# A mixture-of-experts vision layer: the first expert product turned round, with w1's columns as weights

## The chip, the cores and the metric

The kernel runs on one core of one Trainium2 chip. The metric is the device time of one execution in microseconds (us). Engines are called by the names of the profile: PE is TensorE's matmul stream and PEld its weight loads, DVE is VectorE, ACT is ScalarE, POOL is GpSimd, SP is SyncE, which only issues transfers here.

## The reference, cut to what matters

```
h = patches @ W.T + b                      # 64 images, 37 tokens of 192 each: 2368 tokens
h = h + attention(layernorm(h))            # 12 heads of 64, causal in each image
x = layernorm(h)
gate = softmax(x @ gate_w + gate_b); topk_probs, topk_idx = top_k(gate, 2)   # 8 experts
mid = gelu(einsum('nc,ech->neh', x, w1) + b1)          # 192 -> 768
out = einsum('neh,ehc->nec', mid, w2) + b2             # 768 -> 192
h = h + sum over the two chosen experts of topk_probs * out
```

All data is fp32. Counted from the reference with its inputs, the 4736 pairs of a token and an expert fill 40 tiles of at most 128 rows of one expert.

## The kernel before

Tokens are taken three images (111 rows) at a time, so there are NT = 22 token tiles, in NIT = 11 pairs. A first stage embeds them, a second one goes over the pairs with the attention, the gate and the routing; rows that are routed are written by indirect transfers (L454) into `queue` in device memory, a region for each expert. A third stage, the subject here, goes over NTILE = 44 tiles of up to 128 rows of one expert. Which expert a tile has stands in `exptab`, filled at run time. The first NEARLY = 12 tiles are written out one by one and begin while the last token tiles are still in the attention; the other 32 run in a loop of eight rounds of four (U = 4). 40 of the 44 tiles hold real rows with these inputs; the last four are padding and have their own place in the order.

For tile t, every engine has its program in an order written out by hand:

- SP loads the rows (`load_rows`, L381, into `xq`) once `scale` of tile t-4 has been done.
- PE turns them (`turn_rows`, L1339 and L1340) into PSUM bank 0. DVE splits them in `rows_in` (L1002 to L1007): a high part (xh0, xh1) and a low part (xl0, xhl), since the first product is made in fp32r, in parts that are summed.
- PE makes the first product in `up`: rows are the weights of the array, and 384 columns of w1 stream past, in two halves (banks 1 and 2) of five products each: high by high, high by low, low by high, the last 64 features high, and the last 64 with the bias rows (L1356 to L1360). w1 lies in SBUF for all experts in a high and a low part; the column start is a register value that holds the expert.
- ACT makes the gelu of both halves into `hid` (L634).
- `hid` has rows as partitions, so PE turns it in six transposes (`turn_hidden`, L1366) into banks 3 and 4, and DVE (L1012, four of them) and ACT (L639, two) copy the result into `hidt`.
- PE makes the second product in `down`, six plain fp32 products of 192 columns (L1381, two records each).
- DVE adds b2 (`add_bias`, L1022), ACT multiplies by the gate's share (`scale`, L644), and POOL adds the rows to the output by an indirect transfer (`add_rows`, L502). For most tiles POOL waits until the addition of two tiles before has landed; in the first 12 tiles, where the expert changes, and in the padding tiles it waits for the one just before.

PE's order in a loop round is `turn_hidden(t)`, `turn_rows(t+2)`, `up(t+1)`, `down(t)`. DVE's is `hidden_out(t)`, `rows_in(t+2)`, `add_bias(t)`. ACT's is `hidden_out(t)`, `gelu(t+1)`, `scale(t)`.

The high and low parts of w1 are made during the attention: 16 copies on ACT (`high_a`, `high_b`) and 16 subtractions on DVE (`low_a`, `low_b`). The first 128 rows of w1 overwrite `xpar` and `resid` when these are no longer needed, and are loaded late (L373); the last 64 rows are loaded twice (L367). The bias goes through a small tensor in device memory.

Of the kernel before, what the change touches and what calls it, by code (L numbers as in the profile page):

```python
# [6 lines left out]
def vit_tower_kernel(nc, xt, row_bias, bo_rows, tok_wt, w_qkv, b_qkv, w_o, gate_w, gate_b,  # L7
# [11 lines left out]
    fp32, bf16 = mybir.dt.float32, mybir.dt.bfloat16  # L19
# [12 lines left out]
    E, F = b1.shape  # L32
# [24 lines left out]
    b1_split = nc.dram_tensor("b1_split", [2, E * F], fp32).ap()  # L57
# [3 lines left out]
    with ctx:  # L61
# [22 lines left out]

        XP = 4 * NPAD
        EF = E * F
        with nc.sbuf_tensor("xpar", [P, XP], fp32) as xpar, nc.sbuf_tensor("resid", [P, NT * D], fp32) as resid:
            pass
        w1as = sb("w1as", [P, XP + NT * D])
# [8 lines left out]
        w1a = w1as[:, 0:EF].rearrange("p (e f) -> p e f", e=E)  # L98
        w1al = w1as[:, :].bitcast(fp32r)[:, 0:EF]
        w1ah = w1as[:, :].bitcast(fp32r)[:, EF:2 * EF]  # L100
        assert 2 * EF <= XP + NT * D


        with nc.sbuf_tensor("wb", [P, 2 * EF], fp32) as wb:
            pass
        w1bs = sb("w1bs", [P, 2 * EF])
# [23 lines left out]
        assert at <= 2 * EF  # L130
        w1b = w1bs[:, 0:EF].rearrange("p (e f) -> p e f", e=E)
        w1bl = w1bs[:, :].bitcast(fp32r)[0:D1 + 2, 0:EF]
        w1bh = w1bs[:, :].bitcast(fp32r)[:, EF:2 * EF]

# [21 lines left out]
        with ExitStack() as cb:  # L156
# [16 lines left out]
            xh0 = [sbb(f"xh0{u}", [P, P], fp32r) for u in range(2)]  # L173
            xl0 = [sbb(f"xl0{u}", [P, P], fp32r) for u in range(2)]
            xhl = [sbb(f"xhl{u}", [P, P], fp32r) for u in range(2)]
            xh1 = [sbb(f"xh1{u}", [D1 + 2, P], fp32r) for u in range(2)]
            hid = sbb("hid", [P, F])
            hidt = sbb("hidt", [P, KH, P])
            sbb("qk_rest", [P, HC * 2 * W2T - 8 * P - 2 * F])
# [40 lines left out]
            b1r = sbb("b1r", [P, EF // P])  # L220
            b1hl = sbb("b1hl", [P, 2, EF // P])
# [31 lines left out]
            ld_b1, b1_ready, b1_w, b1_in = semb("ld_b1"), semb("b1_ready"), semb("b1_w"), semb("b1_in")  # L253
            ld_w1a, ld_w1b = semb("ld_w1a"), semb("ld_w1b")
# [20 lines left out]
            hia_done, hib_done = semb("hia_done"), semb("hib_done")  # L275
            link_c = semb("link_c")
            xt_full, xt_ready = semb("xt_full"), semb("xt_ready")
            h_full, gelu_done = semb("h_full"), semb("gelu_done")
            ht_full, ht_dve, ht_act = semb("ht_full"), semb("ht_dve"), semb("ht_act")
# [35 lines left out]
            def _(sp):  # L315
# [38 lines left out]
                sp.dma_start(b1r[:, :], b1.rearrange("e f -> (e f)").rearrange("(p n) -> p n", p=P)).then_inc(ld_b1, 16)  # L354
                sp.wait_ge(pads, 1)
                sp.dma_start(acc[NTOK:NTOK + P, :], padrow[:, 0:D]).then_inc(w_acc0, 16)
                sp.wait_ge(b1_ready, 1)
                for m in range(2):
                    sp.dma_start(b1_split[m, :].rearrange("(p n) -> p n", p=P), b1hl[:, m, :]).then_inc(b1_w, 16)
# [14 lines left out]
                sp.wait_ge(b1_w, 32)  # L374
                sp.wait_ge(hib_done, E)
                sp.dma_start(w1b[D1:D1 + 2, :, :].rearrange("a e f -> a (e f)"), b1_split[:, :]).then_inc(b1_in, 16)
# [181 lines left out]
            def _(act):  # L558
# [60 lines left out]
                def high_b(e):  # L619
                    act.wait_ge(ld_w1b, 32)  # L620
                    nc.scalar.copy(w1bh[:, e * F:(e + 1) * F], w1b[:, e, :]).then_inc(hib_done, 1)

                def high_a(e, tiles, residuals=0):

                    act.wait_ge(ld_w1a, 16)
                    act.wait_ge(v_full, 2 * tiles)
                    if residuals:
                        act.wait_ge(h2_done, residuals)
                    nc.scalar.copy(w1ah[:, e * F:(e + 1) * F], w1a[:, e, :]).then_inc(hia_done, 1)
# [7 lines left out]
                def hidden_out(t):  # L637
                    act.wait_ge(ht_full, t * 2 + 2)
                    nc.scalar.copy(hidt[:, 4:KH, :], bank[4][:, 0:(KH - 4) * P]).then_inc(ht_act, 1)  # L639
# [27 lines left out]
                for i in range(LASTP):  # L667
# [22 lines left out]
                    if 1 <= i <= 4:  # L690
                        high_b(2 * i - 2)
                        high_b(2 * i - 1)
# [8 lines left out]
                    if i == 7:  # L701
                        high_a(5, 16, 6)
                        high_a(6, 16, 10)
                        high_a(0, 16)
                    if i == 8:
                        high_a(7, 16, 14)
                        high_a(1, 18)
                    if i == 9:
                        high_a(2, 20)
                v_evac(NT - 1)  # L710
                act.dma_start(w2s[:, W2E:E, :, :], w2[:, W2E:E, :, :]).then_inc(ld_w2, 16)
                high_a(3, NT)
                high_a(4, NT, 2)
# [6 lines left out]
                gelu(0)  # L720
                x2_evac(LASTP - 1)
                hidden_out(0)
                for g in range(NG):
                    pt_evac(NT - 1, g)
                gelu(1)
# [4 lines left out]
                hidden_out(1)  # L730
                gelu(2)
                scale(1, 1)
                hidden_out(2)
                x2_evac(LASTP)
                row_copies(LASTP)
                gelu(3)
                scale(2, 2)
                for t in range(3, NEARLY):
                    hidden_out(t)
                    gelu(t + 1)  # L740
                    scale(t, t % U)

                def body(i, more=True):
                    for u in range(U):
                        hidden_out(i * U + u)
                        if u < U - 1 or more:
                            gelu(i * U + (u + 1))
                        scale(i * U + u, u)
# [6 lines left out]
            def _(dve):  # L755
# [154 lines left out]
                def low_b(e):  # L910
                    dve.wait_ge(hib_done, e + 1)
                    nc.vector.tensor_tensor(w1bl[0:D1, e * F:(e + 1) * F], w1b[0:D1, e, :],
                                            w1bh[0:D1, e * F:(e + 1) * F].bitcast(fp32), ALU.subtract)

                HIGH_A = (5, 6, 0, 7, 1, 2, 3, 4)

                def low_a(n):
                    e = HIGH_A[n]
                    dve.wait_ge(hia_done, n + 1)
                    nc.vector.tensor_tensor(w1al[:, e * F:(e + 1) * F], w1a[:, e, :],  # L920
                                            w1ah[:, e * F:(e + 1) * F].bitcast(fp32), ALU.subtract)

# [75 lines left out]

                def rows_in(t, u):
                    v = u % 2  # L1000
                    dve.wait_ge(xt_full, t + 1)
                    nc.vector.tensor_copy(xh0[v][:, :], bank[0][:, 0:P])  # L1002
                    nc.vector.tensor_copy(xh1[v][0:D1, :], bank[0][0:D1, P:2 * P]).then_inc(link_c, 1)
                    nc.vector.tensor_copy(xhl[v][0:D1, :], bank[0][0:D1, P:2 * P]).then_inc(link_c, 1)
                    dve.wait_ge(link_c, t * 2 + 2)
                    nc.vector.tensor_tensor(xl0[v][:, :], bank[0][:, 0:P], xh0[v][:, :].bitcast(fp32), ALU.subtract)
                    nc.vector.tensor_tensor(xhl[v][D1:P, :], bank[0][0:D1, P:2 * P], xh1[v][0:D1, :].bitcast(fp32),  # L1007
                                            ALU.subtract).then_inc(xt_ready, 1)

                def hidden_out(t):  # L1010
                    dve.wait_ge(ht_full, t * 2 + 1)
                    nc.vector.tensor_copy(hidt[:, 0:4, :], bank[3][:, 0:4 * P]).then_inc(ht_dve, 1)  # L1012
# [49 lines left out]
                for i in range(LASTP):  # L1062
                    t0, t1 = 2 * i, 2 * i + 1
                    sub_max(t1)
                    if i == 0:
                        dve.wait_ge(ld_bo, 16)
                        residual(0)
                        residual(1)
                        dve.wait_ge(ld_b1, 16)
                        link(nc.vector.tensor_copy(b1hl[:, 0, :].bitcast(fp32r), b1r[:, :]))  # L1070
                        nc.vector.tensor_tensor(b1hl[:, 1, :].bitcast(fp32r), b1r[:, :], b1hl[:, 0, :],
                                                ALU.subtract).then_inc(b1_ready, 1)
# [7 lines left out]
                    if 2 <= i <= 5:  # L1080
                        low_b(2 * i - 4)
# [4 lines left out]
                    if i >= 8:  # L1086
                        for n in range(2) if i == 8 else range(3, 5):
                            low_a(n)
# [484 lines left out]
```

## Time and profile before

| what | value |
|---|---|
| median of 3 runs | 553.36 us (553.31 to 553.46) |
| the profiled execution's own time | 553.32 us |
| its span, first to last instruction | 551.5 us |
| mean granted TensorE clock | 0.994 |
| PE / DVE / ACT / POOL busy | 530.9 / 374.8 / 244.4 / 181.3 us |

The busy time of an engine counts records that overlap once. A matmul record lasts longer than the distance to the next one, so the cost of a kind of matmul is read from start to start, not from its length. All times of rows are on the clock of the span.

### The profile page before, as it was taken

Reading aid. Unit: us, or ns where it says so; the run is one execution under the profiler, and the core shown is the slowest. Engines: PE = TensorE matmul, PEld = TensorE weight load, DVE = VectorE, ACT = ScalarE, POOL = GpSimd, SP = SyncE. Lnnn points to the kernel's source line nnn. Section 1 sums busy time; section 2 is a strip of 40 time slices with the busy share of each in tenths; the row PEclk is TensorE's granted clock in tenths of the full one; section 3 lists DMA queues with packets and bytes.
Section 4 is the critical chain, followed back from the end, with each engine's and each line's share of the span. In section 5 each row is a group of like instructions: output and inputs, shape, how many; then the busy total and the mean of one; then the engine's idle time right before and its main releaser. Section 6 shows DMA issues by size and latency. Waiting matters only on the chain.

```text
span 551.5 us, 13332 instructions
## 1 busy us (share of the span) xinstructions
PE 530.9 (96%) x4355; PEld 509.7 (92%) x4356; DVE 374.8 (68%) x1115; ACT 244.4 (44%) x555; POOL 181.3 (33%) x211
## 2 busy tenths in 40 slices
PE   8999999999999999999999989999999999999991
PEld 7999989999999999999999978889999999999991
DVE  4895888687888888697797995675555555555540
ACT  1453355656556555545655653223333333333330
POOL 6332100041415233241415234753333333333332
PEclk9999999999999999999999999999999999999997
DMA  8881047010101010170105521343333232233221
GB/s 325 203 306 59 1 90 151 7 31 16 34 7 33 9 32 23 25 257 12 34 7 153 225 78 32 70 94 48 47 45 43 42 44 43 40 46 43 43 29 16
DMA packets 26799, 39.18 MB, mean 71 GB/s; under 512 B 7772, under 2 KB 23418, under 8 KB 25978
## 3 DMA queue, kind: packets, MB, share of 16 engines
q1 hardware_dynamic: 14206, 25.13, 15.7%
q0 software_dynamic: 11968, 8.09, 11.0%
q10 hardware_dynamic: 576, 5.31, 2.6%
q8 instruction: 31, 0.51, 0.4%
q14 instruction: 18, 0.15, 0.1%
HBM read 27.55 MB, written 10.88 MB: 70 GB/s over the span
## 4 chain that ended last, share of the span: by engine, by line
PE 79%; DVE 11%; DMA 3%; issue 2%; ACT 2%; POOL 1%; DVEq 0%; POOLq 0%; SPq 0%; ACTq 0%
PE bank L1381 14%; PE bank L1208 12%; PE bank L1184 7%; PE bank L1302 6%; PE bank L1224 5%; PE bank L1366 4%; PE bank L1287 4%; PE bank L1243 4%; PE bank L1275 4%; PE bank L1356 3%; PE bank L1358 3%; PE bank L1357 2%; PE bank L1360 2%; PE bank L1359 2%; PE bank L1236 1%
## 5 line engine op out<-in xcount | busy, mean ns | idle before, releaser
L502 POOL DMA_INDIRECT out<-yout,idx x44 | 68.1, 1548 | 121.3 <-ACT yout L644 85.2
L1381 PE MATMUL bank<-w2s,hidt 128*128 x528 | 93.6, 327 | 1.3 <-ACT hidt L639 0.8
L1381 PEld LDWEIGHTS bank<-w2s,hidt 128*128 128x128 f32 x528 | 87.1, 190 | 2.4 <-issue 1.8
L454 POOL DMA_INDIRECT queue<-xr,sli x44 | 63.1, 1433 | 66.2 <-issue 63.5
L1208 PE MATMUL bank<-xpar,wpq 128*128 128x222 f32 (+1 forms) x660 | 83.1, 279 | 1.0 <-issue 0.8
L1208 PEld LDWEIGHTS bank<-xpar,wpq 128*128 128x128 f32 (+1 forms) x660 | 76.8, 191 | 2.6 <-issue 1.1
L1022 DVE TENSOR_TENSOR ysum<-bank,b2s 128x192 f32<-128x192 f32 x44 | 15.7, 357 | 77.5 <-PE bank L1381 77.3
L634 ACT ACTIVATE hid<-bank 128x384 f32<-128x384 f32 x88 | 38.4, 488 | 64.3 <-PE bank L1360 64.3
L583 ACT COPY qk<-bank 128x444 f32<-128x444 f32 x66 | 34.9, 529 | 50.1 <-PE bank L1208 49.9
L644 ACT ACTIVATE yout<-ysum,xq 128x192 f32<-128x192 f32 x44 | 20.1, 456 | 76.7 <-DVE ysum L1022 76.7
L1184 PE MATMUL bank<-wb 128*111 128x192 f32 x264 | 47.2, 329 | 0.8 <-DMA wb<-in_tok_wt 0.8
L1302 PE MATMUL bank<-wo,zt 128*111 128x192 f32 x264 | 46.6, 326 | 0.8 <-ACT zt L603 0.8
L1224 PE MATMUL bank<-wpv,xpar 128*111 128x384 f32 (+1 forms) x220 | 43.9, 345 | 0.0
L1184 PEld LDWEIGHTS bank<-wb 128*111 128x111 f32 x264 | 42.3, 178 | 1.7 <-DMA wb<-in_tok_wt 1.2
L1302 PEld LDWEIGHTS bank<-wo,zt 128*111 128x111 f32 x264 | 41.9, 176 | 1.1 <-ACT zt L603 1.1
L1224 PEld LDWEIGHTS bank<-wpv,xpar 128*111 128x111 f32 (+1 forms) x220 | 36.5, 174 | 1.5
L593 ACT ACTIVATE pr<-pr 111x1332 f32<-111x1332 f32 x22 | 29.0, 1316 | 19.8 <-DVE pr L819 16.1
L846 DVE TENSOR_REDUCE rinv<-pr 111x12 f32<-111x1332 f32 x22 | 33.8, 1536 | 4.3 <-ACT pr L593 4.3
L1356 PE MATMUL bank<-w1as,xh 128*128 x88 | 33.9, 385 | 3.0 <-issue 2.2
L814 DVE TENSOR_REDUCE mx<-bank 111x4 f32<-111x444 f32 x63 | 35.0, 610 | 2.0 <-PE bank L1243 1.8
L1366 PE MATMUL bank<-ident,hid 128*128 128x128 f32 x264 | 36.0, 273 | 0.0
L598 ACT COPY pt<-bank 111x444 f32<-111x444 f32 x66 | 32.6, 529 | 7.1 <-PE bank L1275 7.1
(203 smaller groups left out, 1028.2 us busy)
## 6 DMA issues: line engine op xcount, KB each, us to landing
wb<-in_xt SPq DMA_DIRECT2D x10, 666.0 KB, 7.0
xq<-queue SPq DMA_DIRECT2D x44, 97.0 KB, 1.9
w1bs<-in_w SPq DMA_DIRECT2D x2, 1536.0 KB, 14.7
w1as<-in_w SPq DMA_DIRECT2D x1, 3072.0 KB, 10.9
w2s<-in_w ACTq DMA_DIRECT2D x1, 2880.0 KB, 10.4
out<-h SPq DMA_DIRECT2D x21, 83.2 KB
w2s<-in_w ACTq DMA_DIRECT2D x1, 1728.0 KB, 6.5
wb<-in_w_qkv SPq DMA_DIRECT2D x1, 1152.0 KB, 10.0
```

The costliest lines, as they stand in the source:

```text
L454: nc.gpsimd.indirect_dma_start(out=queue[:, :], out_offset=bass.IndirectOffsetOnAxis(sli[p][0:rows, c:c + 1], 0), in_=xr[p][0:rows, j, k, ...
L502: nc.gpsimd.indirect_dma_start(out=acc[:, :], out_offset=bass.IndirectOffsetOnAxis(idx[u][:, :], 0), in_=yout[u][:, :], in_offset=None, bo ...
L583: nc.scalar.copy(qk[:, c, :, :].rearrange("p a t -> p (a t)"), bank[c % 2][:, 0:2 * W2T]).then_inc(qk_out, 1)
L634: last = nc.scalar.activation(hid[:, n * F // 2:(n + 1) * F // 2], bank[1 + n][:, 0:F // 2], ACT.Gelu)
L814: last = nc.vector.reduce_max(mx[j][:, g * HB:(g + 1) * HB], sv, AX.X)
L1184: last = mm(bank[emb_bank(t)][0:TT, 0:D], xin[n % NX][:, k, j * TT:(j + 1) * TT], wtok[:, k, :], start=(k == 0), stop=(k == KF - 1))
L1208: last = mm(bank[b][:, n * W2T:(n + 1) * W2T], wpq[0:rows, w, cols], xp[0:rows, i, x, :], start=(m == 0), stop=(m == len(STEPS) - 1))
L1224: last = mm(bank[b][0:TT, 0:HD // 2], xp[0:rows, i, x, j * TT:(j + 1) * TT], wpv[0:rows, w, cols], start=(m == 0), stop=(m == len(STEPS) - 1))
L1302: last = mm(bank[o_bank(t)][0:TT, 0:D], zt[j][:, c, :], wo[:, c, :], start=(c == 0), stop=(c == HC - 1))
L1356: mm(o, xh0[v][:, :], w1ah[:, cols], start=True, stop=False)
L1366: last = nc.tensor.transpose(bank[3 + k // 4][:, (k % 4) * P:(k % 4 + 1) * P], hid[:, k * P:(k + 1) * P], ident[:, :])
L1381: last = mm(bank[y_bank(t)][:, 0:D], hidt[:, k, :], w2_f[:, bass.ds(e * (KH * D) + k * D, D)], start=(k == 0), stop=(k == KH - 1))
```

## The change

The first product is turned round. Chunks of 128 columns of w1 are the weights now and the rows stream past, so that the product comes out with the hidden units as partitions, which is what `down` needs; `turn_hidden`, `hidden_out` and `hid` are gone. Everything is plain fp32: no split of w1, none of the rows, no bias rows. The low 64 rows of w1 lie in the upper half of the partitions for even chunks and in the lower half for odd ones, and the rows' last 64 features are copied into both halves. The bias is a column beside the chunks, and gelu adds it. Each expert's w1 (1158 values in a partition) is copied by DVE to one of two fixed places ahead of its tile. Two PSUM banks and one `hidt` are there for each of two tiles in turn.

```diff
+        W1N = F + F // 2 + KH
+        w1x = sb("w1x", [P, E, W1N])
+        w1f = [sb(f"w1f{v}", [P, W1N]) for v in range(2)]
...
# SP
-                for r in range(2):
-                    sp.dma_start(w1b[r * D1:(r + 1) * D1, :, :], w1[P:D, :, :]).then_inc(ld_w1b, 16)
+                sp.dma_start(w1x[:, :, 0:F], w1[0:P, :, :]).then_inc(ld_w1, 16)
+                low = w1[P:D, :, :].rearrange("d e (p r f) -> d e p r f", r=2, f=P)
                 for r in range(2):
+                    for p in range(KH // 2):
+                        sp.dma_start(w1x[r * D1:(r + 1) * D1, :, F + p * P:F + (p + 1) * P], low[:, :, p, r, :]).then_inc(ld_w1, 16)
+                sp.dma_start(w1x[:, :, F + F // 2:W1N], b1[:, :, :]).then_inc(ld_w1, 16)
                 for t in range(18):
                     store_h2(t)
-                    if t == 12:
-
-                        sp.wait_ge(v_full, 28)
-                        sp.dma_start(w1a[:, :, :], w1[0:P, :, :]).then_inc(ld_w1a, 16)
...
# ACT
-                def gelu(t):
+                def gelu(t, u):
+                    v = u % 2
                     act.wait_ge(h_full, t + 1)
-                    for n in range(2):
-                        last = nc.scalar.activation(hid[:, n * F // 2:(n + 1) * F // 2], bank[1 + n][:, 0:F // 2], ACT.Gelu)
+                    if not isinstance(t, int) or t >= 2:
+                        act.wait_ge(y_full, t - 1)
+                    for c in range(KH):
+                        last = nc.scalar.activation(hidt[v][:, c, :], bank[1 + 2 * v + c % 2][:, c // 2 * P:(c // 2 + 1) * P], ACT.Gelu,
+                                                    bias=w1f[v][:, F + F // 2 + c:F + F // 2 + c + 1])
...
# DVE
+                def w1_in(t, u):
+                    e = dve.value_load(exptab[0:1, t:t + 1] if isinstance(t, int) else exptab[0:1, bass.ds(t, 1)],
+                                       min_val=0, max_val=E - 1)
+                    if not isinstance(t, int) or t >= 2:
+                        dve.wait_ge(gelu_done, t)
+                    nc.vector.tensor_copy(w1f[u % 2][:, :], w1x[:, :, :].rearrange("p e n -> p (e n)")[:, bass.ds(e * W1N, W1N)]).then_inc(w1_ready, 1)
                 def rows_in(t, u):
                     v = u % 2
                     dve.wait_ge(xt_full, t + 1)
+                    nc.vector.tensor_copy(x0[v][:, :], bank[0][:, 0:P])
+                    nc.vector.tensor_copy(x1[v][0:D1, :], bank[0][0:D1, P:2 * P])
+                    nc.vector.tensor_copy(x1[v][D1:P, :], bank[0][0:D1, P:2 * P]).then_inc(xt_ready, 1)
+                    if not isinstance(t, int) or t >= 2:
+                        w1_in(t, u)
...
+                dve.wait_ge(ld_w1, 128)
+                w1_in(0, 0)
+                w1_in(1, 1)
                 dve.wait_ge(scored, NT)
...
# PE
                 def up(t, u):
-                    e = expert(t)
                     v = u % 2
+                    hb = 1 + 2 * v
                     pe.wait_ge(xt_ready, t + 2)
+                    pe.wait_ge(w1_ready, t + 1)
+                    if not isinstance(t, int) or t >= 2:
+                        pe.wait_ge(gelu_done, t)
+                    if isinstance(t, int) and t == 0:
+                        pe.wait_ge(sub0_done, 1)
+                    if isinstance(t, int) and t == 1:
+                        pe.wait_ge(sub_done, NT)
+                    def place(c):
+                        return bank[hb + c % 2][:, c // 2 * P:(c // 2 + 1) * P]
+                    for c in range(KH):
+                        mm(place(c), w1f[v][:, c * P:(c + 1) * P], x0[v][:, :], start=(c < 2), stop=False,
+                           skip_group_check=(c >= 2))
+                    for c in range(KH):
+                        rows = slice(c % 2 * D1, (c % 2 + 1) * D1)
+                        last = mm(place(c), w1f[v][rows, F + c // 2 * P:F + (c // 2 + 1) * P], x1[v][rows, :], start=False, stop=True,
+                                  skip_group_check=(c >= 2))
+                    last.then_inc(h_full, 1)
...
                     for u in range(U):
-                        turn_hidden(i * U + u)
...
-                        down(i * U + u)
+                        down(i * U + u, u)
```

The old bodies of `up` and `rows_in` and all of `high_a`, `high_b`, `low_a`, `low_b`, `turn_hidden` and both `hidden_out` are removed, with their calls and the transfers of the bias parts.

## Rows read from the trace of the kernel before

**Rows 1.** The page, part 1: busy time of each engine.
```profile
PE 530.9 (96%) x4355; PEld 509.7 (92%) x4356; DVE 374.8 (68%) x1115; ACT 244.4 (44%) x555; POOL 181.3 (33%) x211
```

**Rows 2.** Windows: stretch, its length, busy PE, PEld, DVE, ACT, POOL, clock, DMA.
```profile
180.00:230.00 50.00, 50.00 (x502) 48.09 (x501) 40.39 (x102) 26.37 (x54) 15.77 (x18) 1.00 0.09 22
...
372.00:532.00 160.00, 160.00 (x1046) 158.97 (x1044) 81.76 (x281) 55.52 (x140) 53.88 (x35) 1.00 0.30 43
```

**Rows 3.** Timeline of one loop tile on PE: start, length, line, operation.
```profile
443.45 2.11 PE L1381 MATMUL bank<-w2s,hidt 128*128 x12
...
445.40 0.82 PE L1366 MATMUL bank<-ident,hid 128*128 128x128 f32 x6
...
446.06 0.27 PE L1339 MATMUL bank<-ident,xq 128*128 128x128 f32 x1
...
446.20 0.42 PE L1356 MATMUL bank<-w1as,xh 128*128 x1
...
448.05 2.11 PE L1381 MATMUL bank<-w2s,hidt 128*128 x12
```

**Rows 4.** Timeline of PE in the attention: other shapes of matmul.
```profile
201.93 1.48 PE L1243 MATMUL bank<-qk 64*111 64x111 f32 x24
203.35 2.02 PE L1224 MATMUL bank<-wpv,xpar 128*111 128x384 f32 x10
205.20 0.94 PE L1275 MATMUL bank<-ident,pr 111*111 111x111 f32 x8
...
213.47 1.37 PE L1208 MATMUL bank<-xpar,wpq 128*128 128x222 f32 x10
214.69 0.94 PE L1275 MATMUL bank<-ident,pr 111*111 111x111 f32 x8
...
311.82 0.87 PE L1224 MATMUL bank<-wpv,xpar 128*111 128x384 f32 x4
312.62 0.58 PE L1236 MATMUL bank<-mask,member 40*111 40x444 bf16 x3
```

**Rows 5.** Groups by form on ACT and DVE: busy us, mean ns of one.
```profile
L634 ACT ACTIVATE hid<-bank 128x384 f32<-128x384 f32 x88 | 38.4, 488 | 64.3 <-PE bank L1360 64.3
...
L644 ACT ACTIVATE yout<-ysum,xq 128x192 f32<-128x192 f32 x44 | 20.1, 456 | 76.7 <-DVE ysum L1022 76.7
L639 ACT COPY hidt<-bank 128x256 f32<-128x256 f32 x44 | 15.5, 353 | 0.1
...
L849 DVE TENSOR_TENSOR pr<-pr,rinv 111x1332 f32<-111x1332 f32 x22 | 33.9, 1539 | 0.1
...
L1007 DVE TENSOR_TENSOR xhl<-bank,xh 64x128 fp32r<-64x128 f32 x44 | 12.5, 284 | 0.6
```

**Rows 6.** Timeline of ACT and SP in one loop tile.
```profile
441.52 0.46 ACT L644 ACTIVATE yout<-ysum,xq 128x192 f32<-128x192 f32 x1 [1.59 <-DVE ysum L1022]
...
442.83 9.48 SPq L381 DMA_DIRECT2D xq<-queue  x3
```

**Rows 7.** The issues of L381, all 44: time to landing.
```profile
DMA to landing us min/median/max: 1.8/1.9/10.1
```

**Rows 8.** Timeline of DVE where the expert tiles begin.
```profile
313.57 2.69 DVE L920 TENSOR_TENSOR w1as<-w1as 128x768 fp32r<-128x768 f32 x3
```

**Rows 9.** Timeline of PE where the expert tiles begin.
```profile
319.92 0.44 PE L1356 MATMUL bank<-w1as,xh 128*128 x1 [0.68 <-DVE pr L834]
...
367.09 0.33 PE L1339 MATMUL bank<-ident,xq 128*128 128x128 f32 x1 [0.40 <-DMA xq<-queue]
```

**Rows 10.** Waits of PE from 330 to 372: total, times, longest.
```profile
PE bank L1356 <- issue: 2.2, 6, 0.5
```

**Rows 11.** The chain that ended last: start, length, what.
```profile
363.29 3.76 DMA xq<-queue
...
539.26 3.52 DMA out<-yout,idx
```

**Rows 12.** POOL's timeline, its last addition.
```profile
543.79 1.54 POOL L502 DMA_INDIRECT out<-yout,idx  x1 [2.99 <-issue]
```

More of the change, by code:

```diff
@@ L31, in vit_tower_kernel @@
     DH = HD // H
-    E, F = b1.shape
+    E, F = w1.shape[1:]
     D1 = D - P
@@ L56, in vit_tower_kernel @@
     bqkv_split = nc.dram_tensor("bqkv_split", [2, 3 * HD], fp32).ap()
-    b1_split = nc.dram_tensor("b1_split", [2, E * F], fp32).ap()
     queue = nc.dram_tensor("queue", [(E + 1) * REGION, ROW], fp32).ap()
@@ L85, in vit_tower_kernel @@
         XP = 4 * NPAD
[L86 to L89, printed above, removed]
+        xpar = sb("xpar", [P, XP])
+        resid = sb("resid", [P, NT * D])
         XHI, XLO, XHL, XH1 = range(4)
@@ L97, in vit_tower_kernel @@
         assert 3 * HD == (NT - BT) * D and HD % D == 0
[L98 to L104, printed above, removed]
-            pass
-        w1bs = sb("w1bs", [P, 2 * EF])
+        WB = 2 * E * F
+        with nc.sbuf_tensor("wb", [P, WB], fp32) as wb:
+            pass
+        W1N = F + F // 2 + KH
+        w1x = sb("w1x", [P, E, W1N])
+        w1f = [sb(f"w1f{v}", [P, W1N]) for v in range(2)]
+        sb("w1_rest", [P, WB - (E + 2) * W1N - 48])
         NX, KH0 = 4, 2
@@ L129, in vit_tower_kernel @@
         at += 2 * BW
[L130 to L133, printed above, removed]
+        assert at <= WB
         wo = sb("wo", [P, HC, D])
@@ L172, in vit_tower_kernel @@
                 pass
[L173 to L179, printed above, removed]
+            x0 = [sbb(f"x0{u}", [P, P]) for u in range(2)]
+            x1 = [sbb(f"x1{u}", [P, P]) for u in range(2)]
+            hidt = [sbb(f"hidt{u}", [P, KH, P]) for u in range(2)]
+            sbb("qk_rest", [P, HC * 2 * W2T - 4 * P - 2 * F])
             idx = [sbb(f"idx{u}", [P, 1], u32) for u in range(U)]
@@ L719, in _ @@
                 zt_evac(NT - 2, 1)
-                gelu(0)
+                gelu(0, 0)
                 x2_evac(LASTP - 1)
-                hidden_out(0)
                 for g in range(NG):
                     pt_evac(NT - 1, g)
-                gelu(1)
+                gelu(1, 1)
                 zt_evac(NT - 1, 0)
@@ L729, in _ @@
                 scale(0, 0)
-                hidden_out(1)
-                gelu(2)
+                gelu(2, 2)
                 scale(1, 1)
-                hidden_out(2)
                 x2_evac(LASTP)
                 row_copies(LASTP)
-                gelu(3)
+                gelu(3, 3)
                 scale(2, 2)
                 for t in range(3, NEARLY):
-                    hidden_out(t)
-                    gelu(t + 1)
+                    gelu(t + 1, t + 1)
                     scale(t, t % U)
@@ L744, in body @@
                     for u in range(U):
-                        hidden_out(i * U + u)
                         if u < U - 1 or more:
-                            gelu(i * U + (u + 1))
+                            gelu(i * U + (u + 1), u + 1)
                         scale(i * U + u, u)
@@ L908, in slots @@
                                             ALU.mult).then_inc(slot_done, 1)
[L910 to L921, printed above, removed]
                 def first_tail():
@@ L1001, in rows_in @@
                     dve.wait_ge(xt_full, t + 1)
[L1002 to L1012, printed above, removed]
+                    nc.vector.tensor_copy(x0[v][:, :], bank[0][:, 0:P])
[3 more added lines that the diff above has]
+                        w1_in(t, u)
                 def add_bias(t, i, u):
@@ L1068, in _ @@
                         residual(1)
[L1069 to L1072, printed above, removed]
                     if i >= 1:
@@ L1085, in _ @@
                         early_places()
-                    if i >= 8:
-                        for n in range(2) if i == 8 else range(3, 5):
-                            low_a(n)
                     sub_max(t1 + 1)
@@ L1098, in _ @@
                         early_tables()
-                    if 2 <= i <= 5:
-                        low_b(2 * i - 3)
-                    if i == 8:
-                        low_a(2)
-                    if i == 9:
-                        low_a(5)
-                low_a(6)
-                low_a(7)
+                dve.wait_ge(tables, 1)
+                dve.wait_ge(ld_w1, 128)
+                w1_in(0, 0)
+                w1_in(1, 1)
                 dve.wait_ge(scored, NT)
-                dve.wait_ge(tables, 1)
-                for v in range(2):
-                    nc.vector.memset(xh1[v][D1:D1 + 2, :].bitcast(fp32), 1.0)
                 dve.sem_inc(y_added, 1)
@@ L1120, in _ @@
                 rows_in(1, 1)
-                hidden_out(0)
                 rows_in(2, 2)
@@ L1135, in _ @@
                 add_bias(2, 0, 2)
-                hidden_out(3)
                 slots(LASTP)
@@ L1141, in _ @@
                 for t in range(4, NEARLY):
-                    hidden_out(t)
+                    if t + 2 == NEARLY:
+                        dve.wait_ge(tables, 3)
                     rows_in(t + 2, t % U + 2)
@@ L1346, in up @@
                 def up(t, u):
-                    e = expert(t)
-                    v = u % 2
-                    pe.wait_ge(xt_ready, t + 2)
-                    for n in range(2):
-                        o = bank[1 + n][:, 0:F // 2]
-                        if isinstance(t, int) and t == 0 and n == 1:
-                            pe.wait_ge(sub0_done, 1)
-                        cols = bass.ds(e * F + n * F // 2, F // 2)
-                        mm(o, xh0[v][:, :], w1ah[:, cols], start=True, stop=False)
-                        mm(o, xh0[v][:, :], w1al[:, cols], start=False, stop=False)
-                        mm(o, xl0[v][:, :], w1ah[:, cols], start=False, stop=False)
-                        mm(o, xhl[v][:, :], w1bh[:, cols], start=False, stop=False)
-                        last = mm(o, xh1[v][:, :], w1bl[:, cols], start=False, stop=True)
@@ L1361, in up @@
-                    last.then_inc(h_full, 1)
-                def turn_hidden(t):
-                    pe.wait_ge(gelu_done, t + 2)
-                    for k in range(KH):
-                        last = nc.tensor.transpose(bank[3 + k // 4][:, (k % 4) * P:(k % 4 + 1) * P],
-                                                   hid[:, k * P:(k + 1) * P], ident[:, :])
-                        if k in (3, KH - 1):
-                            last.then_inc(ht_full, 1)
-                w2_f = w2s[:, :, :, :].rearrange("p e k d -> p (e k d)")
@@ L1373, in down @@
-                def down(t):
-                    e = expert(t)
-                    pe.wait_ge(ht_dve, t + 1)
-                    pe.wait_ge(ht_act, t + 1)
+                    v = u % 2
+                    hb = 1 + 2 * v
+                    pe.wait_ge(xt_ready, t + 2)
+                    pe.wait_ge(w1_ready, t + 1)
[3 more added lines that the diff above has]
+                        pe.wait_ge(sub0_done, 1)
@@ L1377, in down @@
+                    last.then_inc(h_full, 1)
+                w2_f = w2s[:, :, :, :].rearrange("p e k d -> p (e k d)")
+                def down(t, u):
+                    e = expert(t)
+                    pe.wait_ge(gelu_done, t + 2)
                     pe.wait_ge(y_added, t + 1)
@@ L1380, in down @@
                     for k in range(KH):
-                        last = mm(bank[y_bank(t)][:, 0:D], hidt[:, k, :], w2_f[:, bass.ds(e * (KH * D) + k * D, D)],
+                        last = mm(bank[y_bank(t)][:, 0:D], hidt[u % 2][:, k, :], w2_f[:, bass.ds(e * (KH * D) + k * D, D)],
                                   start=(k == 0), stop=(k == KH - 1))
@@ L1481, in _ @@
                 pe.wait_ge(ld_w2, 32)
-                down(0)
-                turn_hidden(1)
+                down(0, 0)
                 rank_job(LASTP - 1)
@@ L1487, in _ @@
                 o_job(NT - 1)
-                down(1)
-                turn_hidden(2)
+                down(1, 1)
                 x2_job(LASTP)
@@ L1493, in _ @@
                 gate_job(LASTP)
-                down(2)
-                turn_hidden(3)
+                down(2, 2)
                 rank_job(LASTP)
@@ L1498, in _ @@
                 up(4, 0)
-                down(3)
+                down(3, 3)
                 for t in range(YB, NEARLY):
-                    turn_hidden(t)
                     turn_rows(t + 2, (t + 2) // U, (t + 2) % U)
@@ L1507, in _ @@
                         pe.wait_ge(rank_out, NIT)
-                    down(t)
+                    down(t, t)
                 def body(i, more=True):
                     for u in range(U):
-                        turn_hidden(i * U + u)
                         if u < U - 2:
```

52 lines of the change are left out of this document (2 added, 50 removed).

## The prediction, made before the changed kernel was run

> **What bounds the kernel now.** I read the page's busy times first: PE 96% [rows 1]. Then the busy time by stretch, to see where PE is really full. In the attention (180 to 230 us) PE is busy for all of 50.00 us, with DVE at 40.4 and ACT at 26.4; in the loop over the expert tiles (372 to 532) it is busy for all of 160.00, with DVE at 81.8, ACT at 55.5 and POOL at 53.9 [rows 2]. So work taken from ACT and DVE is worth nothing by itself; only PE's own time per tile counts, until something else becomes late.
>
> Next, one loop tile on PE, start to start [rows 3]: `down` 443.45 to 445.40, 1.95 us; six transposes of the hidden tile to 446.06, 0.66; two transposes of the rows to 446.20, 0.14; `up` to 448.05, 1.85. The sum is 4.60 us.
>
> The end does not lie on PE. POOL's last addition starts at 543.79 [rows 12], after the one at 539.26 took 3.52 us to land [rows 11]: 4.53 from start to start when one addition waits for the one before. The last four tiles (40 to 43) are padding and all wait so. Before, PE's 4.6 and this 4.53 are about the same, so it hides. Whatever PE gains after tile 39 will be lost there.
>
> **The change on PE.** Removed: six transposes, 0.66 us per tile, and `up`'s ten fp32r records, 1.85. Added: six fp32 products with 128 features and six with 64. A plain fp32 product has two records (`down`: six products, 12 records, 1.95 / 12 = 0.1625 us for 192 columns [rows 3]), so `up` gets 24 records, each with a weight load.
>
> - *The 12 full records*, 128x128 weights and 128 columns. The streaming alone scales from `down` to 0.1625 x 128 / 192 = 0.108. The loads: six transposes with 128x128 weights take 0.66, 0.110 each [rows 3]; ten records with 128x128 weights and 222 columns take 213.47 to 214.69, 0.122 each [rows 4]. No row has both at once. Bounds 0.110 and 0.130 (a little over the dearer row, as here load and stream are equally long and may not overlap quite); I take 0.113, near the transposes, because `down` shows that plain fp32 hides its loads fully. 12 x 0.113 = 1.36.
> - *The 12 half records* (64 rows, halves of the array in turn, two banks in turn). The scores have this very pattern: 24 records of 64 rows and 111 columns from 201.93 to 203.35 [rows 4], 0.059 each, about half of what the full array takes. By 128 / 111 that is 0.068, 12 x 0.068 = 0.82. If they did not overlap they would cost as the full ones.
> - *Going from full to half array.* Before the scores four records of 384 columns last from 311.82 to 312.62, 0.80 [rows 4]; ten such records from 203.35 to 205.20 [rows 4] take 1.85, so four 0.74: 0.06 for the entry. The exit is inside the 0.059. I add 0.06; below it 0, above it see the rivals.
>
> `up` is then 1.36 + 0.82 + 0.06 = 2.24, and the tile 1.95 + 0.14 + 2.24 = 4.33 us: **0.27 less**. With the bounds, `up` is 2.13 to 2.45 and the tile 0.38 to 0.06 less.
>
> The Trainium skill says the same stretch is a risk: "TensorEngine Tiling (Array Packing)", Key Properties, has it that changing the tiling mode, not just the tile, drains TensorE. The new `up` changes mode twice per tile. The row shows 0.06 for the entry and so speaks for a cheap drain; a drain taken in full is among the rivals.
>
> **What becomes late next, per tile.**
> - *The rows' load.* `scale` ends at 441.98, SP issues at 442.83, [rows 6] and the rows land 1.9 later (median [rows 7]), at 444.73; that is 3.92 after `down` had ended at 440.81, one period before 445.40 [rows 3]. Before, the transposes of the hidden tile lay ahead of `turn_rows`. Now `turn_rows` stands right behind `down`, 4.33 after. Slack 0.4: covered, but a load that lands 0.5 later stops PE. The floor of the tile is about 3.95.
> - *Gelu.* Six instructions of 128 columns. From 384 and 256 columns (488 and 353 ns), 128 columns take 218 ns; with a column operand 192 columns take 456 [rows 5]. So 1.3 to 2.5 us for six, I take 2.0. `scale` cannot start before `down` and the bias add anyway, 2.66 after `down`'s first record, and gelu starts 0.2 after it: 2.46 of cover. `down` itself needs gelu one whole `up` and `down` later (4.2 us). Hidden; above 2.46 it would delay `scale` and eat the 0.4 of the load.
> - *DVE.* Out go the copy of the hidden tile and two of five `rows_in` steps. Three steps remain (0.284 each at most [rows 5]), and the copy of 1158 values: 1332 values take 1.54 [rows 5], so 1.36 or, if a copy of one operand goes twice as fast, about 0.7. With the bias add some 2.9 of 4.33 plus two register loads. The copy ends about 1.3 before `up` needs it. It waits for gelu two tiles earlier, done by then; only `add_bias` is queued behind it, and that waits for `down`.
> - *POOL* does 1.54 per tile; alone where the expert changes does it need 4.53, which a tile of the same expert gives back.
>
> **The way in.** DVE ends three subtractions (2.69 us from 313.57 [rows 8]); two copies of w1 with their register loads (1.9 to 3.4) take their place. `up(0)` now waits as a whole for the first scores bank, where its first half used to run ahead; PE waited there until 319.92 [rows 9], so up to 0.9 is laid bare, and no half is gained. But the softmax of the last token tile, which PE then waits for, hangs on DVE alone and comes no later. I set this at 0. From there to the rows' transposes at 367.09 [rows 9]: seven tiles at 0.27, 1.9 us; the gaps "issue" ahead of L1356, six and 2.2 us [rows 10], come from the register load in `up`, which is gone; the turn of the rows for tiles 3 to 6 now waits for `add_bias` right behind `down`, some 0.4 each where nothing else lies between, against it 0.8 to 1.2. The row load for 367.09 took 3.76 [rows 11] because pad rows were being written; that wait stays and moves with tile 4's `scale`. Together 1.9 + 2.2 - 0.8 = **3.3 us** earlier. Loading w1 in one go of 4.7 MB at the start of the attention sets back only the first output stores; attention stays at PE's pace.
>
> **The sum.** From the turn at 367.09 to tile 39 there are 33 periods: 33 x 0.27 = 8.9. With 3.3: 12.2. The last four tiles cost 4 x 4.53 as before. Against the profiled execution's 553.32 (span 551.5 and 1.8 around it, within 0.05 of the median 553.36): 553.3 - 12.2 = **541.1 us**. With a tile 0.38 less it is 553.3 - 12.5 - 4.1 = 536.7; with 0.06 less, 553.3 - 2.0 - 1.8 = 549.5.
>
> **The rivals.**
> - *Halves do not overlap* (the slower side). If the 12 half records cost as full ones, `up` is 24 x 0.113 + 0.06 = 2.77, the tile 0.26 more: 33 x 0.26 + 1.0 on the way in, 563 us. For it: weights of 128 columns and an accumulation into banks just written, unlike the scores. Against: same order, same data type, other half and other bank each time. It turns slower when a half record costs over 0.093.
> - *The mode change is dear.* If both changes let the array run empty, each lays bare what a record lasts beyond its distance. A record of `down` lasts 2.11 - 11 x 0.1625 = 0.32 [rows 3], 0.16 more than its distance: 0.32 for two changes in place of 0.06. Then a tile takes 4.59, as before, and the way in gives 3.3 - 7 x 0.26 = 1.5: 552 us. The 0.06 of the row speaks against. (The rule of the Trainium skill in "TensorEngine Tiling (Array Packing)", Key Properties, is this case taken in full.)
> - *The load of rows sets the pace.* If it lands 0.5 later, or gelu pushes `scale` back, a tile is about 4.45: 553.3 - 4.6 - 2 = 547 us.
> - *DVE late.* If the copy runs at one value a step and waits for gelu, `add_bias` slips past `down`'s end, delaying `scale` and the load: a tile at 4.7: 33 x 0.11 more than before, less the 3.3 of the way in and 0.5 at the end, 553.3 + 3.6 - 1 = 556 us, its way in spoilt too.
> - *All hidden by the additions.* If POOL stayed serial in the loop, 4.53 per tile, the gain would be 2 + 3.3: 548 us. For it: the first 12 tiles are serial. Against: in the loop POOL waits for ACT.
>
> **Chances.** Forecast case (536 to 550) 0.62; load or serial POOL (546 to 551) 0.12; dear mode change 0.08 (half of it inside 0.2% of before); halves not overlapping 0.10; DVE or another late engine 0.08. The change surely does what it says. The measurement tells 0.2% (1.1 us) from no change. Faster: 0.62 + 0.12 and 0.04 of the mode change, 0.78; same 0.04; slower 0.18. The range 536 to 557 leaves out the halves' case and little of the rest; the likeliest case's own is 536.7 to 549.5.
>
> **What would show it.** L1366, L1012 and L639 are gone; two `down` starts in the loop are 4.33 apart; the full part of `up` lasts 1.36 and the half part 0.82 to 0.88; PE stays busy from 372 on with no wait for xq; gelu's six take about 2.0; POOL's last four starts are 4.53 apart and PE ends well before them. The prediction is wrong if the half records are 0.1 apart, if PE waits for xq, ACT or w1's copy in each tile, or if a gap of over 0.1 stands at the mode change.

## The result, and the profile after

The changed kernel takes 551.04 us (median of 20 runs) where the kernel before takes 553.5: a ratio of 0.9955, with a 95% interval of 0.9943 to 0.9968. That is 2.5 us less, where 12.2 were forecast. The time lies inside the range that was given and on the forecast side, but the gain is a fifth of what was forecast.

The busy times of the page, part 1 of the kernel after, answer to [rows 1]:

```profile
PE 529.1 (96%) x4707; PEld 499.2 (91%) x4708; DVE 342.2 (62%) x1007; ACT 257.0 (47%) x671; POOL 184.4 (34%) x211
```

DVE has lost 33 us of work, PE hardly 2. The windows (stretch, length, busy PE, PEld, DVE, ACT, POOL, clock, DMA) answer to [rows 2]: PE is still busy all the time, now with 1328 records where it had 1046.

```profile
372.00:532.00 160.00, 159.91 (x1328) 150.43 (x1326) 66.06 (x208) 74.05 (x245) 56.27 (x35) 1.00 0.30 43
```

One loop tile in the timeline of PE and its neighbours (start, length, engine, line; ... marks lines left out), which answers to [rows 3] and [rows 6]:

```profile
441.40 2.22 PE L1299 MATMUL bank<-w2s,hidt 128*128 x12
441.51 1.66 ACT L604 ACTIVATE hidt<-bank,w1f 128x128 f32<-128x128 f32 x6 [1.47 <-PE bank L1286]
...
443.45 0.27 PE L1255 MATMUL bank<-ident,xq 128*128 128x128 f32 x1
...
443.67 1.50 PE L1281 MATMUL bank<-x,w1f 128*128 128x128 f32 x12
...
444.84 0.77 DVE L940 COPY w1f<-w1x 128x1158 f32 x1
...
445.10 0.94 PE L1286 MATMUL bank<-x,w1f 64*128 64x128 f32 x12
...
445.97 2.22 PE L1299 MATMUL bank<-w2s,hidt 128*128 x12
```

From `down` (L1299) at 441.40 to the next at 445.97 a tile takes 4.57 us, not 4.33. Start to start: `down` 2.05, the rows' transposes 0.22, the full part of `up` 1.43, its half part 0.87. The copy of w1 (0.77) and the six gelus (1.66) lie beside this, and nothing makes PE wait: from 372 to 532 the list of PE's waits is empty.

Before the loop, in the windows' stretch of 330 to 372, PE's waits are these (who on whom, total, times, longest); the "issue" gaps of [rows 10] are gone, and DVE's bias add has come in their place:

```profile
PE bank L1255 <- DVE ysum L959: 1.9, 3, 0.8
PE bank L1255 <- DMA xq<-queue: 1.1, 1, 1.1
PE bank L1224 <- DVE xr L818: 0.8, 1, 0.8
```

In the timeline, the rows' transposes that stood at 367.09 [rows 9] start 2.0 earlier, and POOL's last addition, at 543.79 in [rows 12], starts 2.3 earlier. So most of the gain was made on the way in:

```profile
365.07 0.33 PE L1255 MATMUL bank<-ident,xq 128*128 128x128 f32 x1 [1.10 <-DMA xq<-queue]
...
541.51 1.54 POOL L480 DMA_INDIRECT out<-yout,idx  x1 [3.00 <-issue]
```

### The profile page after: what moved, and what is told of

Read it like the earlier page. It is cut to its first block, busy times and chain, and to the rows that moved or that the text cites. A ratio compares the mean times of both kernels' runs of the same rounds, so it can differ in the third digit from the quotient of the medians.

```text
span 549.3 us, 13734 instructions
## 1 busy us (share of the span) xinstructions
PE 529.1 (96%) x4707; PEld 499.2 (91%) x4708; DVE 342.2 (62%) x1007; ACT 257.0 (47%) x671; POOL 184.4 (34%) x211
## 4 chain that ended last, share of the span: by engine, by line
PE 82%; DVE 9%; DMA 3%; issue 2%; ACT 2%; DVEq 1%; POOL 0%; SPq 0%; POOLq 0%; ACTq 0%
PE bank L1299 15%; PE bank L1124 12%; PE bank L1281 10%; PE bank L1100 8%; PE bank L1218 7%; PE bank L1286 6%; PE bank L1140 5%; PE bank L1203 4%; PE bank L1159 4%; PE bank L1191 4%; PE bank L1152 2%; DVE rinv L794 1%; DVE pr L797 1%; DMA out<-yout,idx 1%; DMA wb<-in_tok_wt 1%
## 5 line engine op out<-in xcount | busy, mean ns | idle before, releaser
L480 POOL DMA_INDIRECT out<-yout,idx x44 | 70.5, 1602 | 117.7 <-ACT yout L611 60.6
L604 ACT ACTIVATE hidt<-bank,w1f 128x128 f32<-128x128 f32 x264 | 73.1, 375 | 66.5 <-PE bank L1286 66.5
L1299 PE MATMUL bank<-w2s,hidt 128*128 x528 | 97.4, 334 | 0.8 <-DVE ysum L959 0.8
L1299 PEld LDWEIGHTS bank<-w2s,hidt 128*128 128x128 f32 x528 | 84.7, 190 | 6.1 <-issue 1.2
L1281 PE MATMUL bank<-x,w1f 128*128 128x128 f32 x528 | 66.3, 275 | 0.4 <-DVE pr L782 0.4
L1281 PEld LDWEIGHTS bank<-x,w1f 128*128 128x128 f32 x528 | 62.5, 192 | 0.7 <-issue 0.6
L1286 PE MATMUL bank<-x,w1f 64*128 64x128 f32 x528 | 41.3, 289 | 0.0
L566 ACT COPY vs<-bank 111x384 f32<-111x384 f32 x44 | 20.9, 480 | 39.1 <-PE bank L1140 39.1
L1286 PEld LDWEIGHTS bank<-x,w1f 64*128 64x128 f32 x528 | 32.9, 187 | 5.3
```

What stands on the lines that cost most here:

```text
L480: nc.gpsimd.indirect_dma_start(out=acc[:, :], out_offset=bass.IndirectOffsetOnAxis(idx[u][:, :], 0), in_=yout[u][:, :], in_offset=None, bo ...
L604: last = nc.scalar.activation(hidt[v][:, c, :], bank[1 + 2 * v + c % 2][:, c // 2 * P:(c // 2 + 1) * P], ACT.Gelu, bias=w1f[v][:, F + F // ...
L1281: mm(place(c), w1f[v][:, c * P:(c + 1) * P], x0[v][:, :], start=(c < 2), stop=False, skip_group_check=(c >= 2))
L1286: last = mm(place(c), w1f[v][rows, F + c // 2 * P:F + (c // 2 + 1) * P], x1[v][rows, :], start=False, stop=True, skip_group_check=(c >= 2))
L1299: last = mm(bank[y_bank(t)][:, 0:D], hidt[u % 2][:, k, :], w2_f[:, bass.ds(e * (KH * D) + k * D, D)], start=(k == 0), stop=(k == KH - 1))
```

## The experiments

Theory A after the result: the records are no dearer than forecast, and what is missing is the change between full and half array, about 0.39 us for the two changes of a tile (what is left of 4.57 after 1.95 for `down`, 0.22 for the transposes, 1.34 for the full records and 0.67 for the half ones). Theory B: the change is free, and the half pairs and `down` are dearer in themselves. All ratios are to the kernel before, on the same chip.

**The low features on the full array** (e1_one_mode).

```diff
-  rows = slice(c % 2 * D1, (c % 2 + 1) * D1)
-  last = mm(place(c), w1f[v][rows, F + c // 2 * P:F + (c // 2 + 1) * P], x1[v][rows, :], ...)
+  xc = (x1, x1o)[c % 2]          # upper half zero in x1, lower half zero in x1o
+  last = mm(place(c), w1f[v][:, F + c // 2 * P:F + (c // 2 + 1) * P], xc[v][:, :], ...)
```

> This kernel makes the low 64 features' products with the full array: the rows' last 64 features lie beside zeros in the other half, so that 12 full records stand where 12 half records stood, and the array never changes mode. Theory A (each change between full and half array costs about 0.20 us, 0.39 per tile, and the half records themselves cost 0.056 each): a loop tile goes from 4.57 to 1.95 + 0.22 + 24 x 0.1115 = 4.85 us, `down` falls from 2.05 to 1.95 from its first record to the next operation's, time about 561 us. Theory B (the change of mode is free, a pair of half records costs 0.145, and `down` is slower for another reason): the tile goes to 4.57 - 0.87 + 1.34 = 5.04 with `down` still at 2.05, time about 568 us.

Measured: 562.95 us, ratio 1.017 (1.0153 to 1.0187). The timeline of PE, a tile from 440.24 to 445.09:

```profile
440.24 0.27 PE L1259 MATMUL bank<-ident,xq 128*128 128x128 f32 x1
...
440.46 1.50 PE L1285 MATMUL bank<-x,w1f 128*128 128x128 f32 x12
...
...
443.14 2.12 PE L1303 MATMUL bank<-w2s,hidt 128*128 x12
445.09 0.27 PE L1259 MATMUL bank<-ident,xq 128*128 128x128 f32 x1
```

The tile is 4.85, as theory A has it, and `down` is 1.95 again. The 24 full records take 443.14 - 440.46 = 2.68, that is 0.1117 each. The rows' transposes take 0.22 here too, without any change of mode.

**No low features** (e2_no_low): the six products with the last 64 features are left out.

> This kernel leaves out the products with the last 64 features (the 12 half records), so the array never changes mode and PE has 1.95 + 0.22 + 1.34 = 3.51 us of work in a tile. Theory A and B differ only in `down` (1.95 or 2.05). It asks what comes next behind PE. If the load of the rows is next, a tile stops falling at about 4.0 us (scale's end 1.0 after down's, 0.85 to SP's issue, 2.0 to land), PE waits about 0.5 per tile for xq, and the time is about 532 us. If POOL's additions were serial the tile would stay at 4.53 (550 us); if nothing else binds it is 3.51 (515 us).

Measured: 525.74 us, ratio 0.9482 (0.9462 to 0.9502). The timeline of PE, ACT and SP; this tile takes 4.00 us (440.28 to 444.28), and it is the load of the rows that PE waits for:

```profile
440.28 0.33 PE L1255 MATMUL bank<-ident,xq 128*128 128x128 f32 x1
...
441.06 0.46 ACT L611 ACTIVATE yout<-ysum,xq 128x192 f32<-128x192 f32 x1 [0.88 <-DVE ysum L959]
...
442.34 3.93 SPq L359 DMA_DIRECT2D xq<-queue  x2
...
444.28 0.32 PE L1255 MATMUL bank<-ident,xq 128*128 128x128 f32 x1 [0.27 <-DMA xq<-queue]
```

So the floor that the prediction worked out for the load (3.95) was right, and it lies about 0.6 below where PE is. The time fell by 6 us more than expected. The starts of `down` in the two profiled executions say where most of that lies. For the eighth tile they are 370.04 here and 372.44 in the kernel after, so 2.4 had been gained on the way in, which the expectation left out. For the 42nd they are 503.93 and 528.30: 34 periods of 3.94 on average, where the kernel after has 4.58, give 22.0 and not 19. The serial additions at the end give back 0.8, which leaves 23.6 between the two last additions (517.94 and 541.51). The profiled execution was itself 1.7 slower than the median of this kernel.

**Four changes of mode in place of two** (e3_four_changes).

```diff
+  for part in ((0, 1), (2, 3, 4, 5)):
+      full records of the chunks in part
+      half records of the chunks in part
```

> The same 24 records of `up` in another order: full records of chunks 0 and 1, half records of 0 and 1, full records of 2 to 5, half records of 2 to 5. That is four changes of mode per tile in place of two, with the same work and the same pairs. Theory A: 0.39 us more per tile, 4.96, time about 565 us. Theory B: no change, 4.57 and 551 us.

Measured: 566.97 us, ratio 1.0229 (1.021 to 1.0248). The timeline of PE, a tile from 440.18 to 445.15, 4.97 us:

```profile
440.18 2.22 PE L1299 MATMUL bank<-w2s,hidt 128*128 x12
442.24 0.27 PE L1255 MATMUL bank<-ident,xq 128*128 128x128 f32 x1
...
442.45 0.61 PE L1282 MATMUL bank<-x,w1f 128*128 128x128 f32 x4
443.00 0.49 PE L1286 MATMUL bank<-x,w1f 64*128 64x128 f32 x4
443.42 1.16 PE L1282 MATMUL bank<-x,w1f 128*128 128x128 f32 x8
444.50 0.72 PE L1286 MATMUL bank<-x,w1f 64*128 64x128 f32 x8
445.15 2.22 PE L1299 MATMUL bank<-w2s,hidt 128*128 x12
```

The same records in another order, with two more changes of mode, cost 0.40 more per tile. So the change has a price of its own, 0.20 on average; going to half and going back always come together here, so what one of the two costs alone is not shown. Theory B, by which the order is worth nothing, is out.

**All half products in the same half** (e4_same_half): `rows = slice(0, D1)` for every chunk.

> All six half products take their weights and rows from the first 64 partitions (for odd chunks that is the wrong part of w1, so their low part is another number), so no two of them can run at once. The changes of mode stay. If the half records are cheap because two run at once, they now cost 0.1115 each, a tile goes to 4.57 + 0.67 = 5.24 us and the time to about 575 us. If they are cheap because 64 rows load and stream faster, nothing changes, 4.57 and 551 us.

Measured: 576.7 us, ratio 1.0422 (1.0401 to 1.0442). In PE's timeline the tile takes 445.49 - 440.25 = 5.24, and the half part 441.90 to 443.44, 1.54 where it took 0.87:

```profile
440.25 0.27 PE L1255 MATMUL bank<-ident,xq 128*128 128x128 f32 x1
...
441.90 1.60 PE L1286 MATMUL bank<-x,w1f 64*128 64x128 f32 x12
443.44 2.22 PE L1299 MATMUL bank<-w2s,hidt 128*128 x12
445.49 0.27 PE L1255 MATMUL bank<-ident,xq 128*128 128x128 f32 x1
```

So two half products do run at once and give back 0.67 per tile; the rival of halves that do not overlap is out for the kernel after, and this is its price.

**The half part first** (e5_half_first): the half records stand ahead of the full ones.

> The half records of `up` stand ahead of the full ones, so the array goes from the transposes of the rows to the halves and from the halves to the full records of the same tile; `down` follows full records. Still two changes of mode per tile. Theory A (a change costs about 0.2 us whatever stands on its two sides): a tile stays at 4.57 and the time at 551 us, but `down` falls to 1.95 and the full part rises by 0.1. If the cost hangs on `down` (its long records or its weights), it falls away: 4.47 and 547.5 us.

Measured: 551.47 us, ratio 0.997 (0.9957 to 0.9984). PE's timeline, a tile of 4.58 us (439.96 to 444.54):

```profile
439.96 0.27 PE L1255 MATMUL bank<-ident,xq 128*128 128x128 f32 x1
...
440.27 0.94 PE L1282 MATMUL bank<-x,w1f 64*128 64x128 f32 x12
441.14 1.60 PE L1285 MATMUL bank<-x,w1f 128*128 128x128 f32 x12
442.58 2.12 PE L1298 MATMUL bank<-w2s,hidt 128*128 x12
444.54 0.27 PE L1255 MATMUL bank<-ident,xq 128*128 128x128 f32 x1
```

`down` is back at 1.96, and from the transposes to the first half record it is 0.31 where it was 0.22. The full part takes 1.44 where 0.1 more than 1.43 was expected: it already carried one change at its end (1.43 in place of 1.34) and now carries one at its start. The tile is as long as before, so the cost goes with the change, not with `down`.

**More buffers alone** (p0_buffers), and then **two tiles together** (p1_pairs). The order of PE in a loop round of the second:

```diff
+  up_full(t + 1); up_full(t + 2)
+  up_half(t + 1); up_half(t + 2)
+  turn_rows(t + 3); down(t); turn_rows(t + 4); down(t + 1)
-  turn_rows(t + 2); up(t + 1); down(t)          # per tile
```

> The kernel after, with what a change of order needs and nothing of it: four buffers for w1's copy and for the hidden tile in place of two, the gate's share and the index copied out of xq by DVE so that the next rows can be loaded a tile earlier, and two banks for the second product. The order of PE is unchanged and the array still changes mode twice per tile. If PE alone sets the pace, a tile stays at 4.57 us and the time at that of the kernel after (551 us, 0.9955 of before). If any wait of PE that the profile doesn't show were at work, it would fall.

Measured: 550.25 us, ratio 0.9936 (0.9919 to 0.9953), not to be told from the kernel after. Two half parts in its timeline of PE start 4.57 apart:

```profile
440.95 0.94 PE L1294 MATMUL bank<-x,w1g 64*128 64x128 f32 x12
...
445.52 0.72 PE L1294 MATMUL bank<-x,w1f 64*128 64x128 f32 x8
```

> As p0_buffers, but in the loop (tiles 12 to 43) PE takes two tiles together: both full parts of `up`, both half parts, then both `down`. The same records, but two changes of mode per two tiles. Theory A (0.39 us per pair of changes): a pair takes 2 x 4.18 + 0.39 = 8.75, 4.38 a tile; from tile 12 to tile 39 that is 28 x 0.195 = 5.5 us less than the kernel after, about 545.5 us (0.986 of before), and the last four tiles gain nothing since POOL's additions take 4.53 each. Theory B (the order of the records is worth nothing): 551 us.

Measured: 547.08 us, ratio 0.9887 (0.9866 to 0.9908), clear of both kernels. The timeline of PE:

```profile
449.75 0.33 PE L1273 MATMUL bank<-ident,xq 128*128 128x128 f32 x1
...
450.02 2.12 PE L1318 MATMUL bank<-w2s,hidt 128*128 x12
451.97 0.27 PE L1273 MATMUL bank<-ident,xq 128*128 128x128 f32 x1
...
454.14 1.50 PE L1294 MATMUL bank<-x,w1g 128*128 128x128 f32 x12
455.48 1.50 PE L1294 MATMUL bank<-x,w1f 128*128 128x128 f32 x12
456.92 0.94 PE L1301 MATMUL bank<-x,w1g 64*128 64x128 f32 x12
457.69 0.84 PE L1301 MATMUL bank<-x,w1f 64*128 64x128 f32 x12
458.45 0.33 PE L1273 MATMUL bank<-ident,xq 128*128 128x128 f32 x1
```

A pair takes 458.45 - 449.75 = 8.70, 4.35 a tile, as expected (8.75); the second full part carries one change (1.44 in place of 1.34), the first none, and the second half part only the change back. The gain is 4.0 over the kernel after, and 3.2 over p0_buffers, which ran on the same chip, where 5.5 were expected. The steady rounds give what was expected, and POOL's timeline shows where some 2 us are lost again:

```profile
517.11 1.54 POOL L487 DMA_INDIRECT out<-yout,idx  x1 [0.63 <-issue]
523.66 1.54 POOL L487 DMA_INDIRECT out<-yout,idx  x1 [5.01 <-ACT yout L619]
```

These are the additions of tiles 39 and 40. In p0_buffers they are 4.6 apart, here 6.55, since two `down` now stand close together and the next two come a whole round later. The last four additions begin with tile 40, so they begin that much later. The expectation had the last four tiles gain nothing, but not that they would start late.

## Why the prediction was wrong, step by step

**The bound was right.** PE's own time per tile sets the pace, and the load's floor, the tail of serial additions and the hidden copies came as said: the copy of w1 takes 0.77 (0.7 to 1.36 was given), six gelus 1.66 (2.0), the last two additions stand 4.54 apart (4.53), and the load binds at 3.94 to 4.00 (3.95) when PE has less to do. The faster copy is the rule of the Trainium skill, "VectorE: DVE Perf Modes", The perf-mode tier table, for an fp32 copy inside SBUF: 1158 values in 0.77 against 1332 in 1.54 for an operation with two inputs [rows 5].

**The step that failed is the cost of `up` and its neighbours on PE**, 0.24 us per tile too low. The changes of mode and the transposes were priced too low, and the half records too high, which hid part of it:

| term | forecast | measured |
|---|---|---|
| `down` itself | 1.95 | 1.95 (e1_one_mode) |
| rows' transposes | 0.14 | 0.22 |
| 12 full records | 1.36 | 1.34 |
| 12 half records | 0.82 | 0.67 (e4_same_half less the kernel after) |
| changes of mode | 0.06 | 0.39 (0.40 for two more in e3_four_changes) |
| a tile | 4.33 | 4.57 |

- *"Going from full to half array ... 0.06 for the entry. The exit is inside the 0.059."* This was the main miss: 0.06 where the two changes cost 0.39. The scores' 24 records took 1.42 us, and I read 0.059 from it as the rate of a half record. Narrow windows of the same trace of before show the rate in the middle of the block, and the block of full records behind it without its first record:

```profile
202.28 1.14 PE L1243 MATMUL bank<-qk 64*111 64x111 f32 x18
...
202.77 0.65 PE L1243 MATMUL bank<-qk 64*111 64x111 f32 x8
...
203.61 1.75 PE L1224 MATMUL bank<-wpv,xpar 128*111 128x384 f32 x9
```

  Ten records from 202.28 to 202.77 take 0.49, so 0.049 each, and 24 of them 1.18; the other 0.24 lie at the ends of the block. By columns that is 0.056 for 128, which is what e4_same_half gives (0.67 / 12). An average over a block that begins and ends with a change spreads the change over the records. The entry has the same mistake: the 0.74 for four full records came from ten that begin right behind the scores. The nine from 203.61 to 205.20 [rows 4] take 1.59, 0.177 each, four of them 0.71, and the entry is 0.80 - 0.71 = 0.09. That is what the full part shows in the kernel after (1.43 for 1.34).
- Read by its parts, the half part took 0.87, inside the 0.82 to 0.88 that was said, but by two errors that cancel: the rate was 0.15 too high in all and stood in for the 0.20 of changes inside that part. What the tile lacked falls on the neighbours: 0.10 on the first record of `down`, for which nothing was set, 0.09 on the last full record, and 0.08 at the transposes.
- The rule of the Trainium skill in "TensorEngine Tiling (Array Packing)", Key Properties, is that a change of mode drains TensorE. The runs agree in that the change costs time, 0.20 us on average; what this time consists of they do not separate. The prediction had it as a rival with 0.32 for two and a tile of 4.59, 552 us, at a chance of 0.08. That rival came true, but that its time lies so near is partly luck: it too had the transposes at 0.14 for 0.22 and the half records at 0.82 for 0.67.
- *The transposes of the rows.* The 0.14 was the distance to the first record of the old `up`, which itself lasted 0.42 where the others last 0.34: 0.08 of the transposes' cost stood in `up`, and went out of my sum with it. Where full records of `up` follow them, they take 0.21 to 0.22 (kernel after, e1_one_mode, e3_four_changes), with and without changes of mode elsewhere in the tile.

**The way in**, 3.3 forecast and 2.0 measured at the transposes of 367.09 [rows 9]. The seven tiles gave 7 x 0.02 = 0.1 and not 1.9, by the same failed term. The gaps of "issue" went as said, 2.2. But DVE's bias add cost 1.9 in three waits where 0.8 was set, and the row load's wait grew from 0.40 to 1.10. By these alone nothing would be left, so 2.0 is not the forecast sum with one term mended. Two waits that the sum did not have went away as well. First the lines of the kernel before, then those of the kernel after:

```profile
323.54 2.20 PE L1302 MATMUL bank<-wo,zt 128*111 128x192 f32 x12 [0.81 <-ACT zt L603]
...
353.77 2.21 PE L1381 MATMUL bank<-w2s,hidt 128*128 x12 [0.50 <-DVE xhl L1007]
```

```profile
322.97 2.20 PE L1218 MATMUL bank<-wo,zt 128*111 128x192 f32 x12
...
351.76 2.22 PE L1299 MATMUL bank<-w2s,hidt 128*128 x12
```

The product that waited for ACT now starts 0.6 earlier, and the `down` that waited for the last part of `rows_in`, which is gone, starts 2.0 earlier; from there to 365.07 the lead stays at about 2. What makes up the rest of it was not followed. (One price among the rivals doesn't follow from its own terms either: for a late DVE, 553.3 + 3.6 - 3.3 - 0.5 is 553.1, and the 556 takes a spoilt way in whose size is not worked out.)

**The end.** 33 periods at 0.02 give 0.7 in place of 8.9. With 2.0 that is 2.7, against 2.3 at POOL's last addition and 2.5 in the medians. In the profiled execution of the kernel after, one tile of the loop took 0.35 more than the others; its transposes stand behind a weight load that came late, with nothing in the profile that it waited for:

```profile
411.33 0.14 PEld L1255 LDWEIGHTS bank<-ident,xq 128*128 128x128 f32 x1 [0.38 <-issue]
```

## What to carry to other kernels

Count changes of the array's mode as an item with a price (0.2 us each here, nearly as much as two full records of 128 columns), and group work of one mode across tiles. Don't take a rate from a block's average when the block has a switch at its ends: take the distance of records in its middle (0.049 here, where the average gave 0.059). When an operation is replaced, take the start-to-start time of its neighbours with it, since part of one's cost can stand in the first record of the next.

## What the runs showed of the hardware

A plain fp32 record of 128 columns with 128x128 weights goes at 0.1117 us (e1_one_mode), nearly the same as a transpose of that size (0.110 [rows 3]). Loads and streams overlap: in the loop of the kernel after, weight loads are busy for 150.43 of 160 us while PE is busy for 159.91. Half-array records in alternate halves run two at a time (0.056 each), in the same half one at a time (e4_same_half). A change from full to half array and the change back cost 0.39 together, whatever full records stand around the half ones (transposes and full part in e5_half_first, full part and `down` in the kernel after), and 0.40 for two more in e3_four_changes. In the kernel after this time shows in three places: 0.09 in the full part, 0.20 in the half part and 0.10 in `down`.
